# A state-space block and a two-expert block: plain 32-bit products in place of three split ones

## The edit

Each group of three fp32r products becomes one product of plain F32 operands, and the splitting of weights, of the normalised input, of the gated output and of the hidden layer goes. Weights are loaded straight to where they are used, the tile weights in four parts, the expert weights at the start of the program. The expert bias becomes a product of a row of ones with the bias row, accumulated in PSUM ahead of the down products. The four z blocks move from slots 0, 1, 1, 2 to slots 0, 0, 1, 1; the absolute value and the softplus of the steps come a slot or more earlier, the lead of the decay exponents grows by one in two slots of eight, and in each eighth slot they stand ahead of the projection.

```diff
@@ tables
-    return {0: (0,), 1: (1, 2), 2: (3,)}.get(n, ())
+    return {0: (0, 1), 1: (2, 3)}.get(n, ())
-LEAD = [3, 2, 2, 2, 2, 2, 2, 3]
+PARTS = (0, 4, 10, 18, TILES)
+LEAD = [4, 3, 2, 2, 2, 2, 2, 3]
...
@@ mamba_block, TensorE
-                    r = split3(p_proj[m % 2][:], w_hi[:, k, cols], w_lo[:, k, cols], xh_hi[:, k], xh_lo[:, k], k, k == KT - 1)
+                    r = nc.tensor.matmul(p_proj[m % 2][:], w[:, k, cols], xh[:, k], start=(k == 0), stop=(k == KT - 1))
...
-                    r = split3(t[:, 0:ZA], xh_hi[:, k, cols], xh_lo[:, k, cols], za_hi[:, k], za_lo[:, k], k, k == KT - 1)
+                    r = nc.tensor.matmul(t[:, 0:ZA], xh[:, k, cols], za[:, k], start=(k == 0), stop=(k == KT - 1))
...
-                        r = split3(t[:, j * DM:(j + 1) * DM], yT_hi[:, cols], yT_lo[:, cols],
-                                   wo_hi[:, k], wo_lo[:, k], k, k == KT - 1)
+                        r = nc.tensor.matmul(t[:, j * DM:(j + 1) * DM], yT[:, cols], wo[:, k], start=(k == 0), stop=(k == KT - 1))
...
             def heads_and_octets(n, i):
 
-                for head in early_heads(n, i):
-                    decay_exponents(*head)
+                if n % QH:
+                    for head in early_heads(n, i):
+                        decay_exponents(*head)
...
-                    for c in za_blocks(n):
+                    for c in za_blocks(n)[1:]:
                         project_za(i, c)
...
                     if quad:
                         mix_quad(*quad)
+                    if n % QH == 0:
+                        for head in early_heads(n, i):
+                            decay_exponents(*head)
+                    if n < XT:
+                        project(i, 2 * n)
+                        project_za(i, 2 * n)
+                    project(i, seq(n))
                     if n == SLOTS - 1:
                         norm_transposes(i + 1, i)
-                    if n < XT:
-                        project(i, 2 * n)
-                    project(i, seq(n))
...
@@ mamba_block, ScalarE
-                    for head in last_heads(n, i):
+                    for head in last_heads(n, i) + (early_heads(n, i) if n % QH == 0 else []):
                         decays(*head)
+                    if n == 3:
+                        softplus(i)
                     take_octet(n, i)
...
-            for c in range(4):
-                k, cols = quarter(c)
-                act.wait_ge(s_wld[c], 16)
-                nc.scalar.activation(w_hi[:, k, cols], stage(c), ACT.Copy).then_inc(s_whi, 1)
...
@@ mamba_block, VectorE
-            def split_job(t, hi, lo, count):
-                nc.vector.tensor_copy(hi, t[:]).then_inc(s_tc, 1)
-                dve.wait_ge(s_tc, count)
-                nc.vector.tensor_tensor(lo, t[:], hi.bitcast(F32), ALU.subtract).then_inc(s_tdone["dve"], 1)
...
+                    nc.vector.tensor_copy(xh[:, k], t[:]).then_inc(s_tdone["dve"], 1)
...
+                if n == 2:
+                    abs_a(i)
...
                     if n == SLOTS - 1:
-                        mix(*now)
                         take_norm(i)
...
                     if n == 3:
-                        abs_a(i)
-                    if n == 4:
                         softplus_sum(i)
...
@@ expert_block, TensorE
+                    nc.tensor.matmul(dst, ones[:], bd[:, e], start=True, stop=False)
                     for f in range(FT):
-                        r = split3(p_dn[h][e][:, c * DM:(c + 1) * DM], h_hi[:, e * FT + f, cols],
-                                   h_lo[:, e * FT + f, cols], dn_hi[:, e * FT + f], dn_lo[:, e * FT + f],
-                                   f == 0, f == FT - 1)
+                        r = nc.tensor.matmul(dst, hid[:, e * FT + f, cols], ew_down[:, e * FT + f], start=False, stop=(f == FT - 1))
...
@@ expert_block, ScalarE, GpSimd and VectorE
-                act.wait_ge(f_act, i * HT + m + 1)
-                nc.scalar.activation(h_hi[:, m], hid[:, m % 2], ACT.Copy).then_inc(f_hhi, 1)
...
-            def choose_bias(i):
-            def add_bias(i):
...
-            def hidden_lo(i, m):
-                dve.wait_ge(f_hhi, i * HT + m + 1)
-                nc.vector.tensor_tensor(h_lo[:, m], hid[:, m % 2], h_hi[:, m].bitcast(F32), ALU.subtract).then_inc(f_hlo, 1)
```

More of the change, by code:

```diff
@@ L7 @@
 F32 = mybir.dt.float32
-F32R = mybir.dt.float32r
 BF16 = mybir.dt.bfloat16
@@ L52, in slot_jobs @@
 def slot_jobs(n, first):
-    jobs = ["XH0+", "XH1+"] if n == SLOTS - 1 else []
-    jobs += [f"ZA{c}" for c in za_blocks(n)]
+    jobs = ["XH0+", "XH1+"] if n == SLOTS - 1 else [f"ZA{c}" for c in za_blocks(n)]
     q, v, tag = octet_of(n)
@@ L194, in mamba_block @@
         yg, o_sb = y_sum, u_norm
-        yT_hi, yT_lo = sb("yT_hi", [P, KT * 2 * P], F32R), sb("yT_lo", [P, KT * 2 * P], F32R)
+        yT = sb("yT", [P, KT * 2 * P])
         NL = 2 * QUAD
@@ L231, in mamba_block @@
         s_mats, s_const, s_wo = sem("s_mats"), sem("s_const"), sem("s_wo")
-        s_wld = [sem(f"s_wld{c}") for c in range(4)]
-        s_whi, s_scaled = sem("s_whi"), sem("s_scaled")
-        s_wsplit, s_small = sem("s_wsplit"), sem("s_small")
+        s_wld = {m: sem(f"s_wld{m}") for m in PARTS[:-1]}
+        s_za, s_small = sem("s_za"), sem("s_small")
         s_init, s_pick = sem("s_init"), sem("s_pick")
@@ L256, in mamba_block @@
         s_xn2, s_held = sem("s_xn2"), sem("s_held")
-        s_experts, s_ehi = [sem("s_experts_up"), sem("s_experts_dn")], sem("s_ehi")
+        s_experts = sem("s_experts")
         s_first = sem("s_first")
@@ L360, in tile_of @@
             return n % (2 * QT)
[L364 to L380, removed]
         block = ctx.enter_context(nc.Block())
@@ L387, in _, with load_tiles @@
             w_src = w_tiles.rearrange("(k p) n -> p k n", p=P)
-            def load_quarter(c):
-                k, cols = quarter(c)
-                sp_.dma_start(stage(c), w_src[:, k, cols]).then_inc(s_wld[c], 16)
+            def load_tiles(k):
+                cols = slice(PARTS[k] * P, PARTS[k + 1] * P)
+                sp_.dma_start(w[:, :, cols], w_src[:, :, cols]).then_inc(s_wld[PARTS[k]], 16)
             sp_.dma_start(u_in[:], of_pass(u_p, 0)).then_inc(s_u, 16)
             sp_.dma_start(mats_sb[:], mats[:, 0:3 * P]).then_inc(s_mats, 16)
-            load_quarter(0)
-            load_quarter(1)
+            load_tiles(0)
             sp_.dma_start(cw[:], conv_w).then_inc(s_const, 16)
             sp_.dma_start(cb[:], conv_b).then_inc(s_const, 16)
-            sp_.dma_start(z_silu[:, 0:3, :].rearrange("p a b -> p (a b)")[:, 0:KT * ZA],
-                          w_za.rearrange("(k p) n -> p k n", p=P)).then_inc(s_wo, 16)
+            za_src = w_za.rearrange("(k p) n -> p k n", p=P)
+            sp_.dma_start(za[:, :, 0:DM], za_src[:, :, 0:DM]).then_inc(s_za, 16)
+            sp_.dma_start(a_abs[:, 0:KT], za_src[:, :, DM:ZA]).then_inc(s_za, 16)
             sp_.dma_start(zb[:], z_bias.rearrange("(o n) -> o n", o=1).broadcast_to([P, DM])).then_inc(s_const, 16)
@@ L404, in _ @@
             sp_.dma_start(rw[:], rms_w).then_inc(s_const, 16)
[L405 to L409, removed]
+            load_tiles(1)
+            sp_.dma_start(y_sum[:, 0:KT, :], w_out.rearrange("(k p) n -> p k n", p=P)).then_inc(s_wo, 16)
+            load_tiles(2)
+            load_tiles(3)
+            sp_.dma_start(ew_up[:], w_up.rearrange("e (k p) n -> p (e k) n", p=P)).then_inc(s_experts, 16)
+            sp_.dma_start(ew_down[:], w_down.rearrange("e (f p) n -> p (e f) n", p=P)).then_inc(s_experts, 16)
             def one_pass(i):
@@ L471, in _ @@
                 one_pass(i)
[L474 to L477, removed]
+            sp_.wait_ge(s_experts, 32)
             sp_.wait_ge(s_ln, PAIRS * 13 + 13)
@@ L487, in _ @@
         def _(pe):
[L488 to L492, removed]
             def open_job(name, i):
@@ L509, in project @@
                     pe.wait_ge(s_tap0, i * TILES + m - 1)
-                if i == 0 and m in (0, TILES // 2):
-                    pe.wait_ge(s_wsplit, 4 if m else 2)
+                if i == 0 and m in s_wld:
+                    pe.wait_ge(s_wld[m], 16)
                 for k in range(KT):
@@ L521, in project_za @@
                 if i == 0 and c == 0:
[L522 removed]
+                    pe.wait_ge(s_za, 32)
+                    pe.wait_ge(s_small, KT)
                 for k in range(KT):
                     cols = slice(c * P, (c + 1) * P)
[L525 removed]
+                    r = nc.tensor.matmul(t[:, 0:ZA], xh[:, k, cols], za[:, k], start=(k == 0), stop=(k == KT - 1))
                 r.then_inc(s_tfull, 1)
@@ L685, in project_out @@
                 wait_taken(pe, f"YT{h}-", body)
-                pe.wait_ge(s_small, 5)
+                pe.wait_ge(s_small, 2 * KT)
                 for j in range(2):
@@ L753, in _ @@
                     mix_quad(*quad)
+                if n % QH == 0:
+                    for head in early_heads(n, PAIRS):
+                        decay_exponents(*head)
```

(182 more changed lines are left out.)

41 lines of the change are left out of this document (6 added, 35 removed).

## What the kernel has to compute

```python
x = u                                                   # (16, 256, 256)
x = x + layernorm(mamba(layernorm(x)))
x = x + layernorm(experts(layernorm(x)))

def mamba(u):                                           # 32 heads of width 8, state 64, chunk 128
    proj = einsum('bld,ed->ble', u, W_in)               # 256 -> 4352 conv channels + 256 z + 32 steps
    xBC, z, A_log = split(proj); z = z + z_bias
    A_log = -softplus(A_log)
    xBC = silu(conv_b + sum(shifted(xBC, w) * conv_w[:, w] for w in range(4)))
    X, Bm, Cm = split(xBC)
    Y = ssd(X, A_log, Bm, Cm, 128) + D * X              # decays exp(cumsum differences), states, scores
    yg = Y * silu(z)
    return (yg * rsqrt(mean(yg * yg) + 1e-5) * rms_w) @ W_out.T

def experts(x):                                         # 256 -> 512 -> 256, twice
    mask0 = (argmax(x @ Wg.T) == 0)
    out0 = gelu(x @ W0a.T + b0a) @ W0b.T + b0b
    out1 = relu(x @ W1a.T + b1a) @ W1b.T + b1b
    return out0 * mask0 + out1 * (1 - mask0)
```

## Where the time went without the edit

| | before |
|---|---|
| median of 3 runs | 1415.49 us (1415.41 to 1416.42) |
| profiled execution | 1416.54 us |
| its span | 1414.8 us |
| PE (TensorE matmul) busy | 1186.7 us (84%) |
| DVE (VectorE) busy | 1039.0 us (73%) |
| ACT (ScalarE) busy | 779.3 us (55%) |
| POOL (GpSimd) busy | 483.1 us (34%) |

### Profiler output for the unedited kernel

How to read it: one execution, slowest core, us unless ns; L and a number is a source line. 1 busy time by engine, 2 the same in 40 slices (tenths; PEclk the granted TensorE clock), 3 DMA queues, 4 the chain that set the end, 5 groups by cost and what they waited for, 6 DMA issues and landing times. The chain is left out here.

```text
span 1414.8 us, 26508 instructions
## 1 busy us (share of the span) xinstructions
PE 1186.7 (84%) x10328; PEld 912.0 (64%) x10328; DVE 1039.0 (73%) x1927; ACT 779.3 (55%) x1158; POOL 483.1 (34%) x553
## 2 busy tenths in 40 slices
PE   2789879978987898799879987998799865999995
PEld 2566656656665666567656665676567544999995
DVE  6778868867886788678867887788778853657754
ACT  3475466655665565556556655665566642445452
POOL 2033113512251225122512151316031612675775
PEclk8899999998999899999999998999899976999998
DMA  7000000100010001000100010001000021121211
GB/s 213 8 2 3 16 8 17 32 1 8 17 32 1 9 17 32 1 8 17 32 1 8 17 32 1 8 17 32 1 8 16 17 90 55 41 65 45 81 40 45
DMA packets 33707, 38.65 MB, mean 27 GB/s; under 512 B 2708, under 2 KB 32180, under 8 KB 33072
## 3 DMA queue, kind: packets, MB, share of 16 engines
q1 hardware_dynamic: 33152, 35.92, 8.3%
q0 software_dynamic: 432, 1.05, 0.4%
HBM read 28.83 MB, written 9.18 MB: 27 GB/s over the span
## 5 line engine op out<-in xcount | busy, mean ns | idle before, releaser
L1189 DVE SCALAR_TENSOR_TENSOR bc<-p_proj,cw,bc 128x510 f32<-128x510 f32 (+2 forms) x768 | 561.4, 739 | 194.6 <-ACT bc L789 189.0
L957 POOL TENSOR_SCALAR_AFFINE_SELECT decay<-decay 128x512 f32<-128x512 f32 x256 | 163.0, 637 | 804.5 <-ACT decay L827 804.3
L789 ACT ACTIVATE bc<-p_proj,cb,cw 128x512 f32<-128x512 f32 x256 | 199.0, 777 | 361.1 <-PE p_proj L491 360.5
L491 PE MATMUL p_proj<-xh_hi,w_hi 128*128 128x512 f32 x544 | 248.7, 457 | 55.7 <-DVE bc L1189 34.2
L491 PE MATMUL p_proj<-xh_hi,w_lo 128*128 128x512 f32 x544 | 221.1, 406 | 0.0
L491 PE MATMUL p_proj<-xh_lo,w_hi 128*128 128x512 f32 x544 | 220.9, 406 | 0.0
L1195 DVE TENSOR_TENSOR decay<-p_g,decay 128x512 f32<-128x512 f32 x256 | 174.1, 681 | 34.2 <-PE p_g L595 33.8
L491 PEld LDWEIGHTS p_proj<-xh_hi,w_hi 128*128 128x128 f32 x544 | 106.9, 197 | 112.1 <-DVE bc L1189 49.1
L827 ACT ACTIVATE decay<-p_d 128x512 f32<-128x512 f32 x256 | 152.1, 594 | 37.6 <-PE p_d L581 37.2
L595 PE MATMUL p_g<-bc 64*128 64x128 f32 x2048 | 155.8, 290 | 16.9 <-DVE decay L1195 16.6
L595 PEld LDWEIGHTS p_g<-bc 64*128 64x128 f32 x2048 | 132.0, 194 | 54.3 <-issue 48.4
(11 more groups left out here) (160 smaller groups left out, 2004.4 us busy)
## 6 DMA issues: line engine op xcount, KB each, us to landing
x_in<-u SPq DMA_DIRECT2D x9, 512.0 KB, 3.9
bc<-w_tiles SPq DMA_DIRECT2D x4, 1088.0 KB, 11.5
z_raw<-u SPq DMA_DIRECT2D x8, 512.0 KB, 4.1
x_dram<-u_norm SPq DMA_DIRECT2D x8, 512.0 KB, 3.0
x_in<-x_dram SPq DMA_DIRECT2D x8, 512.0 KB, 3.9
x_res<-x_dram SPq DMA_DIRECT2D x8, 512.0 KB, 4.7
out<-y SPq DMA_DIRECT2D x8, 512.0 KB, 3.0
d_mov<-cs_dram SPq DMA_DIRECT2D x64, 12.0 KB
```

What stands on the lines that cost most here:

```text
L491: r = nc.tensor.matmul(out, x, y, start=(k == 0 and m == 0), stop=(last and m == 2))
L789: nc.scalar.activation(dst, p_proj[m % 2][:], ACT.Identity, bias=cb[:, m:m + 1], scale=cw[:, m, TAPS - 1:TAPS]).then_inc(s_tap3, 1)
L957: pool.affine_select(out=v, in_=v, compare_op=ALU.is_ge, fill=0.0, base=0, pattern=[[0, NBC], [1, P]], channel_multiplier=-1).then_inc(s_m ...
L1189: nc.vector.scalar_tensor_tensor(out=d3[:, :, shift:], in0=src[:, :, :SEQ - shift], scalar=cw[:, m, w:w + 1], in1=d3[:, :, shift:], op0=AL ...
```

## On the chip

The kernel now needs 0.69% more time.

| | before | after |
|---|---|---|
| median | 1415.94 us (4 runs, 1415.41 to 1416.42) | 1425.78 us (4 runs, 1424.01 to 1427.47) |
| ratio after to before | | 1.0069, 95% interval 1.0052 to 1.0087 |
| span of the profiled execution | 1414.8 us | 1422.3 us |
| a pass of the first block | 138.5 us | 131.4 us |
| first up product of the expert block to the end | 226.3 us | 307.9 us |

The kernel is 0.7% slower. A pass is taken from the starts of VectorE's softplus sum, which runs once a pass; the expert block from the first record of an up product to the end of the span. The two parts moved by large amounts against each other: up to the first up product 1188.5 us became 1114.4 us (-74.1), the rest grew by 81.6.

A forecast was written before the change was run, and what follows sets the result against it. TensorE's plain products were taken to set the time in both blocks: +56 us in the first block, +66 in the expert block, -26 for work taken away, together 1511; forecast 1510 us, range 1460 to 1550.

The forecast's parts named there:

- the price of a record of a plain product: On TensorE: a plain product is two records, each twice as slow per column; about 0.44 us for 512 columns.
- this price lands whole on a pass of the first block: First block, TensorE: projections of 34 tiles +13 us a pass, z and the output product about +1.5.
- the expert block: Chain of waits along TensorE without a gap: a pass goes from 26.0 to 34.3 us, +66 us in eight passes.
- the gain between the blocks: Between the two blocks: the load of expert weights and bias is taken away, about 10 us less.
- what the order gives back: First block: earlier softplus shortens the stall before the cumulative sums, VectorE loses four split operations; 7 us a pass back.
- the start: At the start of the kernel: the splitting of the weights is taken away, about 12 us less.
- The strongest way to a faster kernel: First block: loop, not TensorE's sum, bounds it; a pass falls by 14 us, ending near 1343; chance of faster 0.07.

## Afterwards

### Why the prediction was wrong

The forecast was 1510 us, slower by 95; measured were 1425.78 us, slower by 10. The main cause of the measured outcome: plain products cost 99 us in the old order of the first block, 82 of them in the expert block, and the new order (z blocks, softplus and decay exponents issued earlier, the edge between passes rearranged), which came with them, gave 89 back. With split products and the new order alone the kernel took 1308.3 us; with plain products and the old order it took 1514.3 us; with both, 1425.8. So the order is worth 107 us with split products and 89 with plain ones; the products cost 99 us in the old order and 117 in the new one.

**Right: the price of a record of a plain product.** It was read from records at half clock in the trace before: a plain product is two records, each twice as slow per column as a split one. A plain record of 512 columns was put at 0.44 us; the expert block after has twelve in 5.26 us, 0.438 each. The Trainium skill says of this (FP8 and Floating Point Precision, TensorE Precision Notes) "True FP32: 4 passes through PE array"; the traces agree, with two records of about 0.44 us for a 512-column product, 3.8 times the 0.23 us of one split record.

**Wrong: that this price lands whole on a pass of the first block.** The forecast added +14.5 us a pass (13 for the projections, 1.5 for z and output). With only the products changed, in the old order, a pass went from 138.5 to 142.6 us, +4.1. TensorE's busy time rose by 10.6 us, but the time in which it stood still fell by 6.5: before, TensorE idled for 19.6 us of a pass, mostly waiting for ScalarE's decays (8.2 us) and VectorE's taps (4.1); another 1.0 was a wait for the split of the normalised input, which went with the split products. The forecast had called this a loop of waits and then counted TensorE's sum as if it were the bound. The other 3.9 us never became busy time, most of it because the price was set too high: in the new order, with the granted clock at 1.00 in both kernels, the products added 11.4 us of busy time, not 14.5, and the 34 projections of a pass took 65.8 us in place of 55.2, +10.6 where 13 had been forecast. Over eight passes that is (14.5 - 4.1) x 8 = 83 us, the largest part of the miss, 52 of it for the idle time and 31 for work that never appeared. The order's size below adds some 34 us and the earlier start 5; the expert block takes some 20 off, and the gain between the blocks that didn't come 10. In the new order, where only 10.8 us of a pass were idle, the same products cost 7.0.

**Wrong in size: what the order gives back.** 7 us a pass were taken back for the earlier softplus and the lost split operations. The order alone gave 14.1 us a pass with split products and 11.2 with plain ones. The largest stall that it shortened stands in the timeline of the kernel before (engine and line; ACT is ScalarE), and below it the window behind that stall (length, busy us per engine, granted clock, DMA):

```profile
593.59 0.31 ACT L817 ACTIVATE a_abs<-a_abs 128x128 f32<-128x128 f32 x1 [2.27 <-DVE a_abs L1144]
593.91 1.28 ACT L820 ACT_TABLE_LOAD   x1
595.21 0.31 ACT L820 ACTIVATE a_abs<-a_abs 128x128 f32<-128x128 f32 x1
595.53 1.28 ACT L827 ACT_TABLE_LOAD   x1
596.83 0.60 ACT L827 ACTIVATE decay<-p_d 128x512 f32<-128x512 f32 x1
...
597.48 0.60 PE L581 MATMUL p_d<-d_mov,d_stat 46*128 46x128 bf16 x4 [3.68 <-ACT decay L827]
```

```profile
598.00:603.00 5.00, 3.18 (x26) 2.13 (x26) 2.31 (x5) 1.46 (x3) 0.86 (x2) 0.50 0.01 3
```

ScalarE waits for the absolute value, runs the softplus with two table loads of 1.28 us, and only then the next decay, for which TensorE stands 3.68 us. The granted clock is at half (0.50) behind that stall, and TensorE then waits 1.8 us more for the softplus sum. Table loads stand around the softplus in the kernel after too (three of 1.28 us each, from 550.06 us on); what shrank is the time that TensorE stands at this place, now 1.50 us. The longest waits of TensorE over one pass, before and then after (us in total, times, longest us):

```profile
PE p_d L581 <- ACT decay L827: 8.2, 9, 3.7
PE p_proj L491 <- DVE bc L1189: 4.1, 5, 1.7
PE p_t L532 <- DVE sp L1152: 1.8, 1, 1.8
...
PE p_proj L491 <- DVE xh_lo L1121: 1.0, 2, 0.7
```

```profile
PE p_d L541 <- ACT decay L790: 2.0, 4, 1.5
PE p_t L592 <- ACT bc L763: 1.6, 3, 0.9
PE p_proj L475 <- DVE bc L1114: 1.4, 4, 0.7
```

The wait for the decays falls from 8.2 to 2.0 us, and that for the softplus sum goes. The forecast saw the softplus and gave the lead of the decay exponents no term. With only the z blocks and the softplus put back a pass took 135.5 us, with only the lead put back 135.3, with only the pass edge 132.6, against 131.4 with all three new: the lead is worth as much as the softplus.

**Right in kind, short in size: the expert block.** It was held to be TensorE alone, 34.3 us a pass; it is 36.8. The missing part is the bias: 16 records at 0.22 us, 3.6 us a pass, were forecast, and with the bias products left out a pass went from 36.8 to 30.2 us, so they cost 6.6. Without the bias the forecast would have been 30.7. Eight passes of +10.8 us, less some 4.5 us at the block's two ends, make the 81.6 us measured.

**Near: the start. Not seen: the gain between the blocks.** The first softplus sum, which stands early in the first pass, came 17.2 us earlier, where 12 were forecast for the weights that need no splitting; with plain products in the old order it came 13.1 earlier. Of the 10 us forecast between the blocks for the expert weights and the bias load little shows: TensorE's wait ahead of the first up product was 13.7 us before and 13.3 after, and the first pass of the expert block, 3.7 us longer than the next one before, was 2.3 longer after. From the last softplus sum to the first up product 168.1 us became 161.0. That this is the 7.1 by which a pass fell is chance: with the new order alone it was 159.5 us, with plain products in the old order 165.3.

The strongest way to a faster kernel named in the prediction, that the loop is the bound and a pass falls by 14 us, came half true: the pass fell by 7.1 us, since the order's 14.1 had to pay 7.0 for the products.

### What to carry to other kernels

An engine that is 86% busy is not a bound to which new work adds whole: part of it fills waits; the busy time and the rest of a window, listed for products and order crosswise, show how much. Where a change joins a dearer operation with a better order, run each alone: here the order with split products took 1308.3 us, 8.2% less than the change as made. Where one engine runs without a gap, price every small product by the whole pass with and without it, since its own records can be short of what it costs.

### What was not expected of the hardware

Among products with 128 rows of weights, the one with a single row cost more than they did. The bias product has 1 x 128 weights and 256 columns, two records in 0.62 us, 0.31 each; a down record of 128 rows and 256 columns takes 0.216 us among its own kind. The eight down records behind a bias product took 1.92 us in place of 1.73 (8 x 0.216). So each bias product cost about 0.82 us (6.6 us over eight in a pass), not the 0.43 of two records of 256 columns. That it opens an accumulation is not the reason: without it a down product opens it, and all 32 down records still took 0.216 us each. Where the two kinds alternate, the loading of weights shows a gap of 0.33 us at each change; whether the switch of the row count or something else makes it wasn't tried.
